# A two-layer graph network's last projection: three 16-bit products in place of one 32-bit product, transposes a tile ahead, and the row normalization moved to ScalarE

## The edit

`Wo` is split once into two fp16 parts, scaled by 64: `woh`, rounded by ScalarE, and `wol`, the rest, by VectorE. Each turned tile is split in the same way, `oTh` by ScalarE and `oTl` by VectorE. The product becomes three fp16 products per block (high x high, high x low, low x high) accumulated in PSUM, and the addition of the residual divides by 64. TensorE turns tile n+1 ahead of the product of tile n. The normalization of a chunk, `y * rstd - mean * rstd`, is four ScalarE activations with a scale and a bias per row, issued during the next chunk; VectorE works out `less = -mean * rstd`. The loops are unrolled, loads of `o` and `x1` have semaphores of their own, and the first chunk of `o` is loaded ahead of `Wo`.

```diff
-            sp.dma_start(wo[:], Wo.rearrange("h f d -> (h f) d").rearrange("(k p) d -> p k d", p=P)).then_inc(w_in, 16)
-            load(0, 0)
-            load(1, 1)
+            load_o(0)
+            sp.dma_start(wo[:], Wo.rearrange("h f d -> (h f) d").rearrange("(k p) d -> p k d", p=P)).then_inc(w_in, 16)
+            load_x(0)
+            load_o(1)
+            load_x(1)
+            for c in range(C):
+                if c + 2 < C:
+                    sp.wait_ge(y_added, TC * (c + 1))
+                    gate(sp, passed)
+                    load_o(c + 2)
+                    load_x(c + 2)
+                sp.wait_ge(normed, TC * (c + 1))
                 gate(sp, passed)
-                sp.dma_start(out_v[:, ds((2 * i + b) * TC, TC), :], z[:, b]).then_inc(z_out[b], 16)
+                sp.dma_start(out_v[:, c * TC:(c + 1) * TC, :], z[:, c % 2]).then_inc(z_out[c % 2], 16)
...
         @block.tensor
-                pe.wait_ge(t_copied, n + 1)
+            def turn(n):
+                c, t = n // TC, n % TC
+                if t == 0:
+                    pe.wait_ge(o_in[c % 2], 16 * (c // 2 + 1))
+                if n >= 2:
+                    pe.wait_ge(t_low, n - 1)
                 for kb in range(KB):
-                    mm = pe.transpose(turned[:, t % 2, kb * P:(kb + 1) * P], os_[:, b, t, kb * P:(kb + 1) * P], k.identf[:])
+                    mm = pe.transpose(turned[:, n % 2, kb * P:(kb + 1) * P], os_[:, c % 2, t, kb * P:(kb + 1) * P], k.identf[:])
                 mm.then_inc(t_done, 1)
-                pe.wait_ge(t_copied, n + 1 + 2)
-                if not (first and b == 0 and t < 2):
+
+            def project(n):
+                if n == 0:
+                    pe.wait_ge(w_low, 1)
+                pe.wait_ge(t_low, n + 1)
+                if n >= 2:
                     pe.wait_ge(y_added, n - 1)
                 for kb in range(KB):
-                    mm = pe.matmul(ps_y[:, t % 2, :], oT[:, t % 2, kb, :], wo[:, kb, :], start=kb == 0, stop=kb == KB - 1)
+                    for at, (oo, ww) in enumerate(((oTh, woh), (oTh, wol), (oTl, woh))):
+                        mm = pe.matmul(ps_y[:, n % 2, :], oo[:, n % 2, kb, :], ww[:, kb, :], start=kb == 0 and at == 0, stop=kb == KB - 1 and at == 2)
                 mm.then_inc(y_done, 1)
+            turn(0)
+            for n in range(NT):
+                if n + 1 < NT:
+                    turn(n + 1)
+                project(n)
...
         @block.vector
+            def lower(n):
+                dve.wait_ge(t_high, n + 1)
+                if n >= 2:
+                    dve.wait_ge(y_done, n - 1)
+                nc.vector.tensor_tensor(oTl[:, n % 2], turned[:, n % 2, :].rearrange("p (k n) -> p k n", k=KB), oTh[:, n % 2],
+                                        ALU.subtract).then_inc(t_low, 1)
...
-                        nc.vector.tensor_tensor(y[:, b, t, :], ps_y[:, t % 2, :], xs[:, b, t, :], ALU.add).then_inc(y_added, 1)
+                nc.vector.scalar_tensor_tensor(out=y[:, c % 2, t, :], in0=ps_y[:, n % 2, :], scalar=1.0 / WSCALE, in1=xs[:, c % 2, t, :],
+                                               op0=ALU.mult, op1=ALU.add).then_inc(y_added, 1)
...
-                    for t in range(TC):
-                        ins = nc.vector.tensor_scalar(z[:, b, t, :], y[:, b, t, :], mv[:, t, 0:1], rstd[:, t:t + 1],
-                                                      ALU.subtract, ALU.mult)
-                    ins.then_inc(normed, 1)
+                nc.vector.scalar_tensor_tensor(out=less[:, c % 2, :], in0=mv[:, :, 0], scalar=-1.0, in1=r,
+                                               op0=ALU.mult, op1=ALU.mult).then_inc(scaled, 1)
+
+            dve.wait_ge(w_high, 1)
+            nc.vector.scalar_tensor_tensor(out=wol[:], in0=wo[:], scalar=WSCALE, in1=woh[:], op0=ALU.mult, op1=ALU.subtract).then_inc(w_low, 1)
+            lower(0)
+            lower(1)
+            for n in range(NT):
+                add(n)
+                if n + 2 < NT:
+                    lower(n + 2)
+                if n % TC == 1 and n > TC:
+                    scale(n // TC - 1)
+            scale(C - 1)
...
         @block.scalar
+            def raise_o(n):
+                act.wait_ge(t_done, n + 1)
+                if n >= 2:
+                    act.wait_ge(y_done, n - 1)
+                nc.scalar.copy(oTh[:, n % 2], turned[:, n % 2, :].rearrange("p (k n) -> p k n", k=KB)).then_inc(t_high, 1)
...
+            def norm(c):
+                act.wait_ge(scaled, c + 1)
+                if c >= 2:
+                    act.wait_ge(z_out[c % 2], 16 * (c // 2))
+                for t in range(TC):
+                    nc.scalar.activation(z[:, c % 2, t, :], y[:, c % 2, t, :], ACT.Identity, scale=rstd[:, c % 2, t:t + 1],
+                                         bias=less[:, c % 2, t:t + 1]).then_inc(normed, 1)
+
+            raise_o(0)
+            act.wait_ge(w_in, 16)
+            nc.scalar.activation(woh[:], wo[:], ACT.Copy, scale=WSCALE).then_inc(w_high, 1)
+            for n in range(1, NT):
+                raise_o(n)
+                if n > TC and n % TC == 1:
+                    take_root(n // TC - 1)
+                if n > TC and n % TC == 3:
+                    norm(n // TC - 1)
             take_root(C - 1)
+            norm(C - 1)
```

More of the change, by code:

```diff
@@ L1284, in finish @@
         wo = s.sb("wo", [P, KB, D], F32)
+        woh = s.sb("woh", [P, KB, D], F16)
+        wol = s.sb("wol", [P, KB, D], F16)
         os_ = s.sb("os", [P, 2, TC, D], F32)
         xs = s.sb("xs", [P, 2, TC, D], F32)
-        oT = s.sb("oT", [P, 2, KB, P], F32)
+        oTh = s.sb("oTh", [P, 2, KB, P], F16)
+        oTl = s.sb("oTl", [P, 2, KB, P], F16)
         y = s.sb("y", [P, 2, TC, D], F32)
@@ L1292, in finish @@
         root = s.sb("root", [P, TC], F32)
-        rstd = s.sb("rstd", [P, TC], F32)
+        rstd = s.sb("rstd", [P, 2, TC], F32)
+        less = s.sb("less", [P, 2, TC], F32)
         tmp = s.sb("tmp", [P, TC], F32)
@@ L1296, in finish @@
         ps_y = s.ps("ps_y", [P, 2, D], F32)
[L1297 to L1300, removed]
+        w_in, o_in, x_in = s.sem("w_in"), [s.sem("o_in0"), s.sem("o_in1")], [s.sem("x_in0"), s.sem("x_in1")]
+        w_high, w_low, t_done, t_high, t_low = (s.sem(n) for n in ("w_high", "w_low", "t_done", "t_high", "t_low"))
+        y_done, y_added, chain, var_ready, rooted = (s.sem(n) for n in ("y_done", "y_added", "chain", "var_ready", "rooted"))
+        scaled, normed, passed, passed_v = (s.sem(n) for n in ("scaled", "normed", "passed", "passed_v"))
+        z_out = [s.sem("z_out0"), s.sem("z_out1")]
         block = ctx.enter_context(nc.Block())
@@ L1307, in _ @@
         def _(sp):
-            def load(c, b):
-                sp.dma_start(os_[:, b], o_v[:, ds(c * TC, TC), :]).then_inc(c_in[b], 16)
-                sp.dma_start(xs[:, b], x1_v[:, ds(c * TC, TC), :]).then_inc(c_in[b], 16)
-            sp.dma_start(wo[:], Wo.rearrange("h f d -> (h f) d").rearrange("(k p) d -> p k d", p=P)).then_inc(w_in, 16)
-            load(0, 0)
-            load(1, 1)
-            def store(i, b):
-                sp.wait_ge(normed, 2 * i + b + 1)
-                gate(sp, passed)
-                sp.dma_start(out_v[:, ds((2 * i + b) * TC, TC), :], z[:, b]).then_inc(z_out[b], 16)
@@ L1321, in _, with load_o, load_x @@
[L1321 to L1327, removed]
+            def load_o(c):
+                sp.dma_start(os_[:, c % 2], o_v[:, c * TC:(c + 1) * TC, :]).then_inc(o_in[c % 2], 16)
+            def load_x(c):
+                sp.dma_start(xs[:, c % 2], x1_v[:, c * TC:(c + 1) * TC, :]).then_inc(x_in[c % 2], 16)
@@ L1328, in _ @@
             for b in range(2):
-                store(C // 2 - 1, b)
-            for b in range(2):
-                sp.wait_ge(z_out[b], 16 * (C // 2 + 1))
+                sp.wait_ge(z_out[b], 16 * C // 2)
         @block.tensor
         def _(pe):
[L1335 to L1339, removed]
-                pe.wait_ge(t_copied, n + 1)
+            def turn(n):
[4 more added lines that the diff above has]
+                    pe.wait_ge(t_low, n - 1)
@@ L1347, in tile @@
                     pe.wait_ge(y_added, n - 1)
                 for kb in range(KB):
-                    mm = pe.matmul(ps_y[:, t % 2, :], oT[:, t % 2, kb, :], wo[:, kb, :], start=kb == 0, stop=kb == KB - 1)
+                    for at, (oo, ww) in enumerate(((oTh, woh), (oTh, wol), (oTl, woh))):
+                        mm = pe.matmul(ps_y[:, n % 2, :], oo[:, n % 2, kb, :], ww[:, kb, :], start=kb == 0 and at == 0, stop=kb == KB - 1 and at == 2)
                 mm.then_inc(y_done, 1)
-            def pair(i, first):
-                for b in range(2):
-                    pe.wait_ge(c_in[b], 32 * (i + 1))
-                    for t in range(TC):
-                        tile(i, b, t, first)
@@ L1358, in _ @@
-            pair(0, True)
-            with pe.Fori(1, C // 2) as i:
-                pair(i, False)
+            turn(0)
[3 more added lines that the diff above has]
```

(44 more changed lines are left out.)

## The computation

```python
def _layernorm(x, axis=-1, eps=1e-5):
    m = jnp.mean(x, axis=axis, keepdims=True)
    v = jnp.var(x, axis=axis, keepdims=True)
    return (x - m) / jnp.sqrt(v + eps)

# --- layer 0 ---
x = _layernorm(x + _L0_gnn_ref(x, adj, weight, linear_i, linear_j), axis=-1)
# --- layer 1 ---
...
att = jax.nn.softmax(scores, axis=-1)
l1 = jnp.einsum('hqm,hmk,hko->qo', att, v, Wo)
x = _layernorm(x + l1, axis=-1)
```

## Baseline

| what | value |
| --- | --- |
| time, median of 3 | 4261.97 us (4261.85 to 4263.58) |
| time of the profiled execution | 4264.08 us |
| span of the profile | 4260.6 us |
| PE / DVE / ACT / POOL busy, whole span | 89% / 82% / 79% / 10% |
| `finish`: first issue of its loads to the end | 4082.3 to 4260.6 us |
| `finish`: PE / DVE / ACT busy, 4105 to 4180 us | 63.96 / 35.01 / 20.47 of 75 us |
| granted TensorE clock in that stretch | 1.00 |
| DMA share and rate in that stretch | 0.42, 148 GB/s |
| load of one chunk of `o` (1 MB), issue to landing | 5.4 us (median of 8) |
| load of one chunk of `x1` (1 MB), issue to landing | 7.6 us (median of 8) |

### One profiled run, no edit

One profiled execution on the slowest core, in us unless ns is written; L12 is line 12 of the kernel. 1 busy time (PEld: TensorE's weight loads), 2 busy tenths in 40 slices (PEclk: granted clock), 3 DMA queues, 4 the chain that ended last, 5 costly groups with the idle time before them and its releaser, 6 DMA issues. The chain is left out here.

```text
span 4260.6 us, 104547 instructions
## 1 busy us (share of the span) xinstructions
PE 3773.0 (89%) x42884; PEld 2512.9 (59%) x42884; DVE 3499.7 (82%) x6039; ACT 3344.7 (79%) x4233; POOL 439.5 (10%) x635
## 2 busy tenths in 40 slices
PE   7981399999999969919999999999999999999977
PEld 4540399999999924405555555555555555555533
DVE  6655699999999977638888888888888888888734
ACT  3433699999999822209999999999999999999932
POOL 1211100000000000020120201201112011120000
PEclk9995699999999979959999999999999999999989
DMA  9988855555554377662453534444445354353133
GB/s 347 392 287 210 242 175 170 184 188 189 189 188 164 121 206 238 209 174 71 116 138 90 142 95 119 133 101 131 107 108 138 93 142 109 95 143 93 45 111 138
DMA packets 364121, 674.35 MB, mean 158 GB/s; under 512 B 79584, under 2 KB 239408, under 8 KB 326784
## 3 DMA queue, kind: packets, MB, share of 16 engines
q1 hardware_dynamic: 296448, 574.83, 45.3%
q0 software_dynamic: 24064, 84.37, 6.5%
q10 hardware_dynamic: 43136, 8.53, 1.0%
HBM read 524.43 MB, written 143.20 MB: 157 GB/s over the span
## 5 line engine op out<-in xcount | busy, mean ns | idle before, releaser
L1230 DVE CUSTOM_DVE_ANT_0 m_junk<-m_rough,m_rows 128x1024 bf16<-128x1024 f32 x1024 | 1253.5, 1224 | 287.8 <-PE m_rough L1097 226.3
L1179 ACT ACTIVATE m_scores<-m_strip 128x1024 f32<-128x1024 fp8e4 x1024 | 1052.3, 1028 | 102.4 <-POOL m_strip L1028 37.9
L1193 ACT ACTIVATE m_whole<-m_scores 128x1024 int32<-128x1024 f32 x1024 | 1038.0, 1014 | 35.9 <-PE m_scores L1130 25.5
L630 PE MATMUL g_acc<-g_vals,g_pos 128*128 128x130 f16 x8192 | 956.4, 218 | 48.6 <-DVE g_neg L585 48.6
L547 ACT ACTIVATE g_step<-g_arow,k_steep 128x512 fp8e4<-128x512 f32 x1536 | 948.6, 707 | 40.2 <-DVE g_pos L578 37.2
L630 PE MATMUL g_acc<-g_vals,g_neg 128*128 128x130 f16 x8192 | 955.8, 221 | 0.0
L1111 PE MATMUL m_acc<-m_v,m_halves 128*128 128x129 f16 (+1 forms) x16384 | 897.1, 208 | 45.2 <-ACT m_got L1156 45.2
L1111 PEld LDWEIGHTS m_acc<-m_v,m_halves 128*128 128x128 f16 x16384 | 751.0, 98 | 279.8 <-issue 186.5
L630 PEld LDWEIGHTS g_acc<-g_vals,g_pos 128*128 128x128 fp8e4 x8192 | 801.9, 98 | 59.5 <-DVE g_neg L585 37.1
L1125 PE MATMUL m_scores<-m_qA,m_kA 128*128 128x512 f16 x2048 | 780.7, 381 | 5.7 <-ACT m_scores L1179 5.6
L630 PEld LDWEIGHTS g_acc<-g_vals,g_neg 128*128 128x128 fp8e4 x8192 | 784.9, 96 | 0.0
(11 more groups left out here) (161 smaller groups left out, 3005.2 us busy)
## 6 DMA issues: line engine op xcount, KB each, us to landing
g_vals<-scr_gat_v SPq DMA_DIRECT2D x128, 1040.0 KB, 5.1
m_v<-scr_v SPq DMA_DIRECT2D x64, 1032.0 KB, 7.9
a_stage<-in_adj SPq DMA_DIRECT2D x64, 1024.0 KB, 9.3
m_kA<-scr_k_hi SPq DMA_DIRECT2D x128, 512.0 KB, 6.2
scr_row_mask<-a_rowm SPq DMA_DIRECT2D x64, 512.0 KB, 7.6
m_kB<-scr_k_lo SPq DMA_DIRECT2D x64, 512.0 KB, 5.4
m_rows<-scr_row_mask POOLq DMA_DIRECT2D x64, 512.0 KB, 7.3
scr_gat_v<-a_early POOLq DMA_DIRECT2D x32, 520.0 KB, 6.9
```

The costliest lines, as they stand in the source:

```text
L630: mm = pe.matmul(acc[:, b, it, lo:hi], edges[:, n % RING, t, rows], vals[:, b, 4 * j + t, lo:hi], start=j == 0 and t == 0 and lo == 0, sto ...
L1179: nc.scalar.activation(scores[:, n % 2], strip[:, 2 * st:2 * st + 2, :].rearrange("p t i -> p (t i)"), ACT.Copy, bias=-BIG, scale=BIG / ED ...
L1193: nc.scalar.activation(whole[:, st % 2], scores[:, st % 2], ACT.Exp, scale=0.125).then_inc(exped, 1)
L1230: nc.vector.tensor_tensor_reduce(out=junk[:, n % 2], in0=rough[:].rearrange("p a m -> p (a m)"), in1=rows[:, n % TC, n // TC * WIDE:(n // ...
```

## Timing with the edit

Run time went down by 1.1%.

The changed kernel takes 4213.8 us (median of 4, 4211.49 to 4214.85) against 4261.91 us of the kernel before (median of 4), a ratio of 0.9886 with a 95% interval of 0.9872 to 0.9899. The profiled execution of after has a span of 4209.7 us. Its last stage runs from 4080.74 us, where the first load is issued, to the end: 129.0 us, against 4260.6 - 4082.3 = 178.3 us before. The two spans differ by 50.9 us: 49.3 of them lie in this stage, and 1.6 ahead of it, where no code differs.

What follows compares the result with a forecast made beforehand. TensorE was taken to limit the last stage. From 4262 us, 53 are saved in 32 tiles; 6 for ScalarE's block, 2 for the start and 0.5 for the end are added: about 4217 us, range 4208 to 4230.

Steps and rivals of the forecast that it cites:

- 32 tiles, 4.81 to 3.15: Last stage: each 128-row tile drops from 4.81 to 3.15 us on TensorE, saving 53 us over 32 tiles.
- waits for ScalarE's block: Last stage: ScalarE's normalization run delays the next tile's fp16 rounding, about 0.8 us per four tiles, 6 us in all.
- ScalarE's block: Last stage: ScalarE normalizes four tiles in one run, four passes of about 0.6 us after two table loads of 1.28.
- start: Ahead of the last stage's first product: splitting the weights adds about 2 us, only partly hidden by loading o earlier.
- end: End of the last stage: about 0.5 us is added.
- the shorter product: Last stage, TensorE: twelve fp16 products take about 2.62 us where four fp32 ones took 3.70, saving 1.08 per tile.
- the hidden copy: Last stage: turning a tile ahead hides ScalarE's PSUM copy and the gap after it, 0.64 to 0.66 us per tile.
- The fp16 product at 0.22 us from one to the next: Last stage: fp16 products with 512 columns start 0.22 us apart, as elsewhere in this kernel; twelve take about 2.62 us.
- VectorE was not the limit: Last stage: VectorE, with the low part's subtraction added, has about 2.7 us per tile, under TensorE's 3.15.
- The loads: Last stage: chunk period falls from 19.3 to about 13 us; loads of o, 5.4 us before, just in time at 8.

## Afterwards

### Why the prediction was right

The forecast was 4217 us, faster by about 45 us: TensorE, the limit of the last stage, would lose 1.66 us of its 4.81 us per tile, by a shorter product and by a copy hidden behind the product of another tile. Measured were 4213.8 us, 48.1 us faster by the medians; by the two traces the last stage is 49.3 us shorter. **The main cause of the gain is that TensorE works without a gap once the transposes run a tile ahead, with the shorter fp16 product as the second part: a tile takes 3.03 us instead of 4.81.** The terms, by the traces of before and after:

| term | forecast, us | measured, us |
| --- | --- | --- |
| 32 tiles, 4.81 to 3.15 (measured 3.03) | -53 | -57 |
| waits for ScalarE's block | +6 | +6.1 (0.84 once, 1.01 five times, 0.17 at the last) |
| start | +2 | +0.2 |
| end | +0.5 | +1.6 |
| stage | -44.5 | -49.3 (the terms add up to -49.1) |

*How the gain divides.* The forecast gave 1.08 us per tile to the shorter product and 0.64 to 0.66 to the hidden copy. The split was off. With the fp32 product put back and the transposes still ahead, a tile takes 3.87 us, and the stage is 146.1 us long, 32.2 us of the 49.3 gained (4237.89 us against 4269.29 of the kernel before on the same chip). So turning ahead is worth 0.94 us per tile and the fp16 products on top of it 0.84. The 3.70 us that the chain of before shows for the fp32 product hold more than the product needs: behind a wait it takes 3.70, directly behind the transposes 3.44. The forecast booked these 0.26 us on the product.

*The parts don't add.* With fp16 products but each tile's transposes directly ahead of its own product, nothing is gained: 4274.58 us against 4269.29, ratio 1.0013, and a stage of 182.7 us. The split of the tile into two parts puts VectorE's subtraction (0.70) behind ScalarE's rounding (0.59) between transposes and product, and a tile takes 4.60 us, 0.21 less than before; the wait for ScalarE's block of normalizations makes a chunk of four tiles 19.04 us, and after four of the six such waits the product took 4.10 to 4.45 us in place of 2.76, at a granted clock of 0.62 to 0.65.

*The rest of the edit* has little room. Before, 0.12 us in place of 0.04 stands ahead of the product six times in the chain, at most 0.5 us for the loops that are now unrolled; the changed order of the loads shows in the start, below.

*The fp16 product at 0.22 us from one to the next*, taken from another stage, held: 2.59 us for twelve at a granted clock of 1.00. The Trainium skill, in "TensorE: Matmul & The Clock Gate", section "Back-to-back issue gap", gives N / 2.4 + 2.5 ns as the gap of a single product by itself on a warm array, about 216 ns with 512 columns, and about 131 ns per product for a stream of weight loads and products. The trace, where each product has its weight load, agrees with the first figure and not with the second: 2.59 us / 12 = 0.216 us.

*ScalarE's block* cost what was forecast, but in part by luck. The forecast counted two table loads of 1.28 us and four passes of 0.6 us in the block; the passes took 0.74 each, and the loads are not there: the changed stage has one load of 1.28 us, the stage before had 14. What makes the wait is the place of the four normalizations (2.94 us) ahead of the next tile's rounding, and their own wait for VectorE's scale. With the four normalizations given in two pairs the waits are gone, a chunk takes 12.1 instead of 13.13 us, and the stage is 5.8 us shorter. The Trainium skill, in "ScalarE: Activation LUTs", section "Table sets: the hidden batching unit", says that copy and identity are in every table set. The trace after agrees: the roundings and normalizations run behind the roots without a load. In the stage before, seven loads stood at such copies; the reason was not tested.

*Moving the normalization to ScalarE in one block gave nothing.* With it back on VectorE the stage is 125.6 us against 129.0; the four passes of 0.48 us fit on VectorE with a wait of 0.5 us per chunk, where ScalarE's block makes one of 1.0. On ScalarE in two pairs the stage is shortest, 123.2 us. These are stages of one trace each. VectorE was not the limit, as the forecast said: in the changed kernel it was busy 9.31 us of a chunk's 13.14, 2.3 us per tile against 2.7 forecast. The forecast priced the block on ScalarE and did not ask what leaving the work in place would cost. By the whole time the three are not to be told apart (ratio 0.9874 with it back on VectorE and 0.9873 in two pairs, against 0.9886, each with about 0.0015 on either side).

*The start and the end.* The forecast added 2 us for splitting the weights; the start, with what the first product takes above a later one, grew by 0.2. The first product started 13.3 us after the first issue against 12.75 before, whose lines are these:

```profile
4082.30 0.39 SPq L1312
...
4095.05 5.71 PE f_ps_y L1349 x8
```

The split is on that path: it takes 1.92 and 2.29 us, and the first subtraction 0.69. But TensorE had waited for the weights, `o` and the residual together until 10.9 us before, and now the weights land at 8.3 us with the first tiles already turned. The first product ran at a granted clock of 0.63, before at 0.64, and lost 0.3 us less by it (4.29 us against a later 2.59; before 5.71 against 3.70). The end, from the last product, grew from 10.2 to 11.8 us: ScalarE's four passes take 2.94 us where VectorE's took 1.91, and `less` comes on top.

*The loads* of `o` were in time. The forecast saw them just in time at 8 us to landing; they took 6.4 us, with no wait for them in the loop, and 7.6 us with 1.1 us of waits in all once two pairs of normalizations had brought the chunk down to 12.1 us.

### What to carry to other kernels

Before costing a cheaper product, look at what stands between its producer and it: a split that adds an engine to that chain can take the whole gain away unless the producer runs a tile ahead. A product's time read behind a wait can hold more than the same product behind other work (here 3.70 against 3.44 us in fp32, 2.76 against 2.59 for the three fp16 products), so the parts of a change are priced together, not added. Work that moves to an engine which also feeds the bottleneck is given out in small pieces: here a piece of 2.9 us made the bottleneck wait once per chunk, and pieces of 1.5 us did not.

### What was not expected of the hardware

With fp16 products and the transposes not ahead, the granted clock of TensorE fell from 1.00 to a mean of 0.66 in the 5 us behind a wait of 2.03 us; products followed each other at 0.43 us there instead of 0.22, and all twelve took up to 4.45 us instead of 2.76. It did so in four chunks, and not in the first two with the same order of work, where the product behind the wait took 2.76 us at a granted clock of 1.00. The 10 us ahead of each of the six products show no difference: the matmuls were busy 6.40 us and the granted clock was 1.00 in every one. What decides between them stays open.
